# One fused RWKV and mixture-of-experts block: the expert-bias matmul over all 128 rows, and new engine orders

## The edit

The mask and the bias rows are widened from 16 to 128 rows. The rows of `be2` from 16 on are zeros, which VectorE copies there once at the start, before the bias is loaded into the first 16. The bias matmul then contracts over 128 rows, as the others do. The lists of all five engines and of the PSUM banks are written in another order, and three waits are added (in `bias_high`, `weigh` and `ln1_rstd`). The diff also defines copies of some GpSimd helpers on ScalarE and VectorE; no list calls them.

```diff
-        be2 = sb("be2", [2 * E, C], f32r)
+        be2 = sb("be2", [P, C], f32r)
...
-        mask = sb("mask", [2 * E, 2, 2 * NPAIR], f32r)
+        mask = sb("mask", [P, 2, 2 * NPAIR], f32r)
...
@@ tensor, pair_experts
-                    mul(ps, mask[:, b % 2, tile:tile + 1].to_broadcast([2 * E, P]), be2[:, :], start=True, stop=False)
+                    mul(ps, mask[:, b % 2, tile:tile + 1].to_broadcast([P, P]), be2[:, :], start=True, stop=False)
...
@@ tensor, order (start)
-            ranks(0); project_kv(1, 0); project_kv(1, 1); project_kv(1, 2); project_kv(1, 3); project_r(1, 0)
-            project_r(1, 1); y_transposes(0, 0); y_transposes(0, 1); h_transposes(2, 0); h_transposes(2, 1)
-            logits(2); h2_transposes(0, 0); h2_transposes(0, 1); project_kv(2, 0); project_kv(2, 1)
-            project_kv(2, 2); pair_transposes(0); project_kv(2, 3); h_transposes(3, 0); h_transposes(3, 1)
-            logits(3); pair_experts(0); y_transposes(1, 0); y_transposes(1, 1); pair_transposes(1); ranks(1)
+            ranks(0); project_kv(1, 0); project_kv(1, 1); project_kv(1, 2); project_kv(1, 3); project_r(1, 0)
+            project_r(1, 1); y_transposes(0, 0); y_transposes(0, 1); h_transposes(2, 0); h_transposes(2, 1)
+            logits(2); pair_transposes(0); h2_transposes(0, 0); h2_transposes(0, 1); pair_experts(0)
+            pair_transposes(1); pair_experts(1); pair_transposes(2); h_transposes(3, 0); h_transposes(3, 1)
+            pair_experts(2); logits(3); pair_transposes(3); project_kv(2, 0); project_kv(2, 1); ranks(1)
...
@@ scalar
             def bias_high():
                 act.wait_ge(be_loaded, 2 * 16)
-                act_fn(be2[:, :], be_raw, ACT.Identity, bias=0.0,
+                act.wait_ge(be_zeroed, 1)
+                act_fn(be2[0:2 * E, :], be_raw, ACT.Identity, bias=0.0,
...
@@ vector
                 nc.vector.memset(zeros, 0.0).then_inc(zeroed, 1)
+
+                dve.wait_ge(zeroed, 1)
+                copy(be2[:, :], zeros).then_inc(be_zeroed, 1)
...
             def weigh(u):
                 dve.wait_ge(ex_ready, u + 1)
+                from_zero(dve, hits_ready, (u + 1) // 2)
...
-                ts_(mask[:, par, :], owner[0:2 * E, :], vec[0:2 * E, V_ROW8:V_ROW8 + 1], None,
-                    ALU.is_equal).then_inc(route_own, 1)
+                ts_(mask[:, par, :], owner[:, :], vec[:, V_ROW8:V_ROW8 + 1], None, ALU.is_equal).then_inc(route_own, 1)
...
@@ gpsimd
             def ln1_rstd(u):
                 pool.wait_ge(ve1_ready, 2 * u + 2)
+                from_zero(pool, nrm_ready, u)
+                from_zero(pool, xn_ready, u)
...
@@ gpsimd, order (start)
-            make_xn(1); scale_h(1); make_d(0); xx_low(1); send_row(0, 0); send_row(0, 1); send_row(0, 2)
-            send_row(0, 3); send_row(0, 4); wkv_diff(0); ln1_rstd(2); wkv_gate(0); make_g(1); ln1_norm(2)
+            make_g(0); scale_h(1); send_row(0, 0); send_row(0, 1); send_row(0, 2); send_row(0, 3); xx_low(1)
+            make_d(0); send_row(0, 4); send_row(0, 5); send_row(0, 6); send_row(0, 7); send_row(0, 8)
```

More of the change, by code:

```diff
@@ L153, in rwkv_moe @@
         stored = [sem(f"stored{i}") for i in range(NZ)]
-        consts_ready, hi_split, lo_split, be_hi_ready, be_ready = (sem(n) for n in (
-            "consts_ready", "hi_split", "lo_split", "be_hi_ready", "be_ready"))
+        consts_ready, hi_split, lo_split, be_zeroed, be_hi_ready, be_ready = (sem(n) for n in (
+            "consts_ready", "hi_split", "lo_split", "be_zeroed", "be_hi_ready", "be_ready"))
         ln1_own, ve1_ready, r1_ready, nb1_ready = (sem(n) for n in (
@@ L307, in _ @@
[L307 to L316, removed]
@@ new lines, in _ @@
+            load_x_again(1); load_pair(23); store_pair(20); store_pair(21); store_pair(22); store_pair(23)
+            load_x(7); load_pair(24); load_pair(25); store_out(1); load_pair(26); load_pair(27); store_pair(24)
+            store_pair(25); load_pair(28); load_x_again(2); store_out(2); store_pair(26); load_pair(29)
+            store_pair(27); load_pair(30); store_pair(28); load_x_again(3); load_pair(31); load_pair(32)
+            store_pair(29); load_pair(33); store_pair(30); store_pair(31); load_pair(34); store_pair(32)
@@ new lines, in _ @@
+            store_out(3); load_pair(35); load_pair(36); store_pair(33); load_pair(37); store_pair(34); load_pair(38)
+            store_pair(35); load_pair(39); store_pair(36); load_pair(40); store_pair(37); load_pair(41)
+            store_pair(38); store_pair(39); load_pair(42); load_x_again(4); load_pair(43); store_pair(40)
+            store_out(4); load_pair(44); store_pair(41); load_pair(45); store_pair(42); load_pair(46)
+            store_pair(43); load_x_again(5); load_pair(47); store_pair(44); store_pair(45); store_out(5)
@@ new lines, in _ @@
+            pair_experts(12); hidden(0, 7); pair_transposes(13); values(0, 6); h_transposes(4, 1); project_r(3, 0)
+            hidden(1, 0); project_r(3, 1); logits(4); pair_experts(13); hidden(1, 1); pair_transposes(14)
+            values(0, 7); hidden(1, 2); pair_experts(14); pair_transposes(15); hidden(1, 3); values(1, 0)
+            pair_experts(15); y_transposes(3, 0); y_transposes(3, 1); pair_transposes(16); hidden(1, 4)
+            values(1, 1); pair_experts(16); project_kv(4, 0); project_kv(4, 1); pair_transposes(17); hidden(1, 5)
@@ new lines, in _ @@
+            receptance(1, 0); values(1, 2); pair_experts(17); hidden(1, 6); pair_transposes(18); receptance(1, 1)
+            h2_transposes(3, 0); h2_transposes(3, 1); values(1, 3); pair_experts(18); hidden(1, 7)
+            pair_transposes(19); values(1, 4); values(1, 5); values(1, 6); pair_experts(19); pair_transposes(20)
+            hidden(2, 0); h_transposes(5, 0); h_transposes(5, 1); project_r(4, 0); pair_experts(20)
+            pair_transposes(21); project_r(4, 1); logits(5); pair_experts(21); hidden(2, 1); project_kv(4, 2)
@@ new lines, in _ @@
+            project_kv(4, 3); ranks(2); hidden(2, 2); pair_transposes(22); values(1, 7); hidden(2, 3)
+            pair_experts(22); pair_transposes(23); values(2, 0); values(2, 1); hidden(2, 4); pair_experts(23)
+            project_kv(5, 0); project_kv(5, 1); project_kv(5, 2); hidden(2, 5); project_kv(5, 3); values(2, 2)
+            hidden(2, 6); values(2, 3); values(2, 4); hidden(2, 7); y_transposes(4, 0); y_transposes(4, 1)
+            values(2, 5); values(2, 6); receptance(2, 0); project_r(5, 0); h_transposes(6, 0); values(2, 7)
@@ new lines, in _ @@
+            hidden(3, 4); ranks(3); y_transposes(5, 0); y_transposes(5, 1); values(3, 1); hidden(3, 5)
+            pair_transposes(28); values(3, 2); values(3, 3); project_r(6, 0); hidden(3, 6); pair_experts(28)
+            h2_transposes(5, 0); h2_transposes(5, 1); project_r(6, 1); pair_transposes(29); values(3, 4)
+            hidden(3, 7); values(3, 5); pair_experts(29); pair_transposes(30); values(3, 6); values(3, 7)
+            hidden(4, 0); pair_experts(30); pair_transposes(31); hidden(4, 1); values(4, 0); pair_experts(31)
@@ new lines, in _ @@
+            hidden(4, 2); pair_transposes(32); values(4, 1); hidden(4, 3); receptance(4, 0); pair_experts(32)
+            project_kv(7, 0); receptance(4, 1); project_kv(7, 1); pair_transposes(33); hidden(4, 4)
+            project_kv(7, 2); values(4, 2); hidden(4, 5); pair_experts(33); pair_transposes(34); hidden(4, 6)
+            y_transposes(6, 0); y_transposes(6, 1); project_kv(7, 3); pair_experts(34); pair_transposes(35)
+            hidden(4, 7); values(4, 3); values(4, 4); values(4, 5); h2_transposes(6, 0); h2_transposes(6, 1)
@@ new lines, in _ @@
+            pair_experts(41); pair_transposes(42); hidden(5, 6); h2_transposes(7, 0); h2_transposes(7, 1)
+            values(5, 3); pair_experts(42); pair_transposes(43); hidden(5, 7); values(5, 4); pair_experts(43)
+            pair_transposes(44); hidden(6, 0); values(5, 5); values(5, 6); pair_experts(44); pair_transposes(45)
+            hidden(6, 1); values(5, 7); pair_experts(45); pair_transposes(46); hidden(6, 2); values(6, 0)
+            pair_experts(46); hidden(6, 3); pair_transposes(47); values(6, 1); hidden(6, 4); values(6, 2)
@@ L553, in _ @@
+            pair_experts(47); hidden(6, 5); values(6, 3); values(6, 4); hidden(6, 6); values(6, 5); receptance(6, 0)
+            hidden(6, 7); values(6, 6); receptance(6, 1); values(6, 7); receptance(7, 0); receptance(7, 1)
+            hidden(7, 0); hidden(7, 1); values(7, 0); hidden(7, 2); values(7, 1); hidden(7, 3); values(7, 2)
+            hidden(7, 4); values(7, 3); hidden(7, 5); values(7, 4); hidden(7, 6); values(7, 5); hidden(7, 7)
+            values(7, 6); values(7, 7)
         @block.scalar
@@ L670, in pair_out, with ln1_norm, make_xn, scale_h @@
                 act_fn(yp[:, 0:n * C], y_bank[:, 0:n * C], ACT.Copy).then_inc(yp_ready, 1)
+            def ln1_norm(u):
+                act.wait_ge(nb1_ready, 2 * u + 2)
+                from_zero(act, xx_hi_ready, u)
```

(107 more changed lines are left out.)

288 lines of the change are left out of this document (97 added, 191 removed), and 34 rows, old and new, of the table fills.

## What the kernel has to compute

```python
xn = layernorm(x)
# RWKV half
h = ln(xn, ln1_w, ln1_b)
xxx = h + (h - shifted(h)) * ts
k, v, r = xxx @ Wk.T, xxx @ Wv.T, sigmoid(xxx @ Wr.T)
x1 = xn + r * wkv(time_first, k, v)          # a recurrence along the 1024 rows
h2 = ln(x1, ln2_w, ln2_b)
xxx2 = h2 + (rolled(h2) - h2) * ts
attn = x1 + sigmoid(xxx2 @ Wcr.T) * (relu(xxx2 @ Wck.T) ** 2 @ Wcv.T)
# mixture of experts: 8 experts, each row goes to its best 2
gates = softmax(xn @ Wg + bg); top-2, normalised
expert_out = xn @ We[e] + be[e]
out = x + attn + sum over the two experts of gate * expert_out
```

## Where the time went without the edit

| | before |
|---|---|
| median of 3 runs | 599.93 us (595.67 to 600.32) |
| profiled execution | 594.21 us, span 592.3 us |
| TensorE (PE) busy | 481.7 us, 81% of the span |
| VectorE (DVE) busy | 443.0 us, 75% |
| GpSimd (POOL) busy | 353.3 us, 60% |
| ScalarE (ACT) busy | 324.8 us, 55% |
| chain that ended last | PE 70%, DVE 14%, issue 9%, ACT 3%, POOL 3%, DMA 1% |
| bias matmul (line 433) | 92 of them, mean 393 ns |
| expert matmuls (lines 438, 439, 440) | 184 of each, mean 350, 296 and 297 ns |

### Profiler output for the unedited kernel

The page is one execution under the profiler, slowest core; times in us unless marked ns, Lnnn a source line. Parts: engine busy times, 40 slices in busy tenths (PEclk is TensorE's granted clock), DMA queues, the critical chain, the costliest instruction groups (busy, mean ns, idle before and its releaser), DMA issues.

```text
span 592.3 us, 9013 instructions
## 1 busy us (share of the span) xinstructions
PE 481.7 (81%) x2816; PEld 410.7 (69%) x2816; DVE 443.0 (75%) x950; ACT 324.8 (55%) x483; POOL 353.3 (60%) x284
## 2 busy tenths in 40 slices
PE   0764441687899989999799849997979999999794
PEld 0653331576778968887688738895868888888683
DVE  3669968597777597968999998878734767683635
ACT  2483265455557856777357536672558645543241
POOL 3484987966773298556777863778550481514351
PEclk9986765676799999999899969997989999999898
DMA  8940212223323223443233313241521244533232
GB/s 296 369 146 18 97 37 80 71 85 130 116 99 99 72 64 108 137 147 108 85 130 107 90 36 108 72 142 46 187 90 63 89 151 145 169 91 107 62 107 71
DMA packets 50908, 65.52 MB, mean 111 GB/s; under 512 B 4256, under 2 KB 46128, under 8 KB 50352
## 3 DMA queue, kind: packets, MB, share of 16 engines
q1 hardware_dynamic: 44720, 48.17, 25.1%
q0 software_dynamic: 6144, 16.79, 9.1%
HBM read 34.27 MB, written 30.67 MB: 110 GB/s over the span
## 4 chain that ended last, share of the span: by engine, by line
PE 70%; DVE 14%; issue 9%; ACT 3%; POOL 3%; DMA 1%; SPq 0%; POOLq 0%; ACTq 0%; DVEq 0%
PE bank L438 7%; PE bank L433 5%; PE bank L470 5%; PE bank L452 5%; PE bank L453 5%; PE bank L471 5%; PE bank L454 5%; PE bank L472 5%; PE bank L439 4%; PE bank L440 4%; PE bank L416 4%; PE bank L355 3%; PE bank L356 3%; PE bank L357 3%; PE bank L348 2%
## 5 line engine op out<-in xcount | busy, mean ns | idle before, releaser
L1175 POOL DMA_INDIRECT ye<-yg,slot x64 | 71.3, 1115 | 51.1 <-issue 33.2
L1160 POOL DMA_INDIRECT xg<-xnr,slot x64 | 74.0, 1156 | 40.4 <-issue 29.0
L470 PE MATMUL bank<-w_hi,sq_hi 128*128 128x256 f32 x256 | 74.5, 291 | 2.8 <-DVE sq_lo L1028 2.8
L647 ACT ACTIVATE sq<-bank 128x512 f32<-128x512 f32 x64 | 38.2, 597 | 64.3 <-PE bank L454 61.6
L471 PE MATMUL bank<-w_lo,sq_hi 128*128 128x256 f32 x256 | 72.5, 283 | 0.0
L472 PE MATMUL bank<-w_hi,sq_lo 128*128 128x256 f32 x256 | 72.3, 282 | 0.0
L1026 DVE CAST sq_hi<-sq 128x512 fp32r<-128x512 f32 x64 | 35.6, 556 | 43.2 <-ACT sq L649 38.5
L438 PE MATMUL bank<-w_hi,xgT_hi 128*128 x184 | 64.4, 350 | 0.0
L355 PE MATMUL bank<-xx_hi,w_hi 128*128 128x512 f32 x96 | 45.0, 469 | 21.2 <-issue 15.6
L452 PE MATMUL bank<-x_hi,w_hi 128*128 128x512 f32 x128 | 53.7, 419 | 8.4 <-issue 8.4
L440 PE MATMUL bank<-w_hi,xgT_lo 128*128 x184 | 54.6, 297 | 0.0
(11 more groups left out here) (159 smaller groups left out, 1407.8 us busy)
## 6 DMA issues: line engine op xcount, KB each, us to landing
xp<-xg SPq DMA_DIRECT2D x44, 256.0 KB, 2.9
yg<-yp SPq DMA_DIRECT2D x44, 256.0 KB
xg<-yp SPq DMA_DIRECT2D x2, 2944.0 KB, 14.6
xb<-x SPq DMA_DIRECT2D x8, 512.0 KB, 3.6
ye<-x SPq DMA_DIRECT2D x8, 512.0 KB, 3.6
out<-z SPq DMA_DIRECT2D x8, 512.0 KB, 3.0
ye<-weights SPq DMA_DIRECT2D x2, 1024.0 KB, 6.8
z<-weights SPq DMA_DIRECT2D x1, 1280.0 KB, 8.3
```

Of the source, the lines that this page charges most:

```text
L470: mul(ps, hi, w_hi[:, col], start=(j == 0 and t % 2 == 0), stop=False, skip_group_check=True)
L1160: nc.gpsimd.indirect_dma_start(xg[b % 2], bass.IndirectOffsetOnAxis(slot[:, b % 2, n, t:t + 1], 0), xnu(2 * b + t // TU)[:, t % TU * C:(t ...
L1175: nc.gpsimd.indirect_dma_start(ye[:, n, t, :], None, yg[b % 2], bass.IndirectOffsetOnAxis(slot[:, b % 2, n, row:row + 1], 0)).then_inc(ye_ ...
```

## Timing with the edit

Run time went up by 1.0%.

The kernel became slower: 605.36 us median of 20 runs (601.16 to 611.71) against 599.13 us before (594.64 to 602.16), a ratio of 1.0101 with a 95% interval of 1.0072 to 1.0129. The profiled execution has a span of 608.1 us. Medians here are of all executions; the ratios leave out those in the chip's slower state, so that a ratio can differ a little from that of two medians.

The account below looks back on a forecast made before the run. From 160 us on TensorE was taken to set the time. From 599.9 us, 23 came off for the wide bias and 4 for the new orders, and 2 were left for new waits: 575 us, between 560 and 589 us.

Parts of the forecast that it names:

- The orders as a small gain: Three pairs ahead of unit 2's projections, where TensorE stood for 9.49 us: half comes back, 4 us.
- new waits: Waits that the new orders might bring, no place given: 2 us added to the forecast time.
- The bias: Bias matmul of each expert tile, 16 rows to 128: saves 0.31 us per tile, 28.5 us of TensorE over 92 tiles.
- Nine tenths of it on the path: After 160 us, about 82 tiles: of 25 us saved on TensorE, nine tenths shorten the kernel, about 23 us.
- The way to the other side: Pairs put forward delay unit 2's projections and the recurrence; first 160 us grow by 32 us, about 609 us; slower: 0.07.

## Review

### Why the prediction was wrong: the orders

**The main cause.** The new lists lose more than the wide bias gains. With the bias matmul widened and the old lists kept, the kernel took 587.0 us (ratio 0.980 to the kernel before); with the new lists and the narrow bias it took 627.4 us (1.047); with both, 605.4 us (1.010). So with the wide bias the new lists cost 605.4 - 587.0 = 18 us. Of the sum of the forecast, 599.9 - 23 - 4 + 2, the bias was worth 12 us and not 23, and the lists cost 18 us where they were to bring 2. Most of the 18 us comes from the calls up to 200 us: with the old lists to 200 us and the new ones after it the kernel took 592.1 us (ratio 0.990, 0.986 to 0.994), 13 us less than with the new lists throughout and 5 us more than with the old; with the new lists to 176 us and the old ones after it, it took 602.1 us. Putting only the new calls from 95 to 200 us into the old lists brought it to 609.6 us, but there TensorE stood for 22.7 us until the rows of the first pair came, a wait of 1.5 us in the kernel after, so that loss is not the same one.

**The orders as a small gain.** The prediction counted the new lists as 4 us to the good, half of a wait of 9.49 us ahead of unit 2's projections that three pairs would fill, and took off 2 us for new waits. This is the step that failed most, by 20 us and in sign. The pairs did move into the wait, but each of them is handed from TensorE to ScalarE, to VectorE and back, with waits of 2.75, 2.59 and 0.85 us; unit 2's projections went from 108.1 to 123.5 us. By 160 us both orders had done nearly the same TensorE work, 61.1 us at full clock after and 62.1 with the wide bias in the old lists. What differed was the work at hand: the old lists had opened the hidden matmuls of the second half by then, at 156.6 us, and mixed them with the pairs; the new ones opened them at 174.4 us. From 160 to 180 us TensorE did 8.0 us of work with the new lists and 19.8 with the old. The 11.7 us lost there were not made up in any later stretch. That the hidden matmuls opened late is not the whole of it: with their steps moved forward in the new lists, so that they opened at 163.3 us, the kernel still took 603.6 us.

**The wait was not TensorE's to fill.** Each engine did its list in order, so a call that is moved forward brings its own wait with it and makes all behind it wait too. In the kernel after, GpSimd's row sends stood ahead of a step of unit 2's recurrence, ScalarE's exponentials behind that step stood ahead of a pair, and TensorE, with that pair's experts next in its list, stood for 7.65 us. The second half's mix was held up by the same step and stood ahead of the pair on VectorE. With the start of unit 0 put back into the old order, so that its projections came 7.5 us earlier, the kernel took 606.9 us and gained nothing; in its trace four row sends stood ahead of unit 1's next step, and unit 1's projections came at 60.8 us where they came at 59.3.

**The clock took a part of it.** The granted clock from 150 to 180 us was 0.67 after and 0.94 with the wide bias in the old lists, a mixture of 2.4 GHz and its half, 1.2 GHz. TensorE spent 88.5 us of its busy time at the lower level after and 68.7 us with the old lists; the fall at 166.5 us, for one, came in the wait of 7.65 us. Of the 22.2 us between those two profiled spans, 12.0 are more idle time (140.68 and 128.65 us) and 10.1 more busy time for the same work (467.38 and 457.25), the clock's part.

**The bias.** That the matmul of 16 rows costs more than its place was right, but its price was too high. The prediction read 0.31 us a tile from one tile, 28.5 us over 92 tiles. At full clock TensorE saved 22.4 us with the old lists (445.3 to 422.9) and 21.0 with the new, 0.24 us a tile. One tile went from 1.21 to 0.83 us, since the gap ahead of the bias matmul can go as well; but over 128 rows too the step ahead of it often took 0.31 us and the one behind it 0.21, and the tiles took 1.01 us on the mean where they had taken 1.22. Why some of them keep these steps is not shown. The Trainium skill's page "TensorEngine Tiling (Array Packing)", section "Key Properties", says that a change of tiling mode drains TensorE. No run here shows whether 16 rows among 128 are such a change: steps of 0.21, 0.31 and 0.22 us stood around every 16-row matmul, but steps of 0.21 and 0.31 us are seen around some bias matmuls of 128 rows as well.

**Nine tenths of it on the path.** The prediction took 23 us of the bias gain through to the end, from TensorE's share of busy time. With the old lists 12 us of the 22 arrived, and TensorE's idle time rose from 110.6 to 128.6 us (some 5 us of that because the profiled execution before was faster than its median). The busy share of a stretch says how full the engine is, not what the others deliver: where they set the pace at a handover, TensorE only came sooner. In the slower new lists 22 us arrived, 627.4 to 605.4; there the clock gave some back, since TensorE spent 109.2 us of its busy time at the lower level with 16 rows and 88.5 with 128.

**The way to the other side.** The prediction named it: that the pairs put forward delay unit 2's projections and the recurrence, with 609 us. The delay is there, 15 us at the projections, and slower by over 1% had a chance of 0.07. It worked otherwise than told: by 160 us hardly any TensorE work was missing (1.0 us at full clock) where the first 160 us were to grow by 32, and the loss came at once after them, when work that had not been opened was wanted. That 609 us lies near the measured 605.4 is luck: a loss of 32 us less a gain of 23 stood in for one of 18 less 12.

**Left open.** Why the later lists cost 5 us by themselves is not shown; with the old lists to 200 us TensorE waited 22.4 us in 15 waits ahead of pairs' experts from 195 to 420 us, and 6.6 us in four with the old lists throughout, but less elsewhere (all its waits there are 29.1 and 23.3 us). The new lists also load ScalarE's tables eight times more, 10.3 us of that engine, six of these in the later part; worked out from the two traces, 6.4 us of table loads lie on the chain that ended last after, and 1.3 with the wide bias in the old lists. No run takes them out, so they are a rival for these 5 us and for some of the rest. Nor were the waits added in `weigh` and `ln1_rstd` timed alone; in the kernel with the old lists to 200 us they stand too, so there they and the later lists cost 5 us together. The losses of the parts do not add up to that of the whole. Exchanging one engine's whole list alone was not tried, since the lists wait for one another in their order.

### What to carry to other kernels

Here a matmul of 16 rows among matmuls of 128 lengthened its neighbours' steps too, and filling its operands with zeros to 128 rows gained 0.24 us a tile. Read such a gain from many tiles before and after: a single tile showed 0.38 us. With hand-ordered lists, filling a wait with work that has handovers of its own only moves the wait; look for what the moved call holds up, and put first the steps that open much work that waits for nothing. Two changes that come together are to be timed apart: here a gain of 2% in the kernel before lay under a loss of 3%.

### What the runs showed of the hardware that was not expected

GpSimd's layer norm of unit 0 took 3.74 us before and 6.30 us after, the same four instructions. With no VectorE split of a weight beside them they take as little as 2.16 us (unit 1 before, unit 2 after). After, VectorE splits two weights (it subtracts the high part to get the low one) beside it:

```profile
11.88 1.76 DVE L794 TENSOR_TENSOR w_lo<-z,w_hi 128x1536 fp32r<-128x1536 f32 x1 [0.46 <-ACT w_hi L560]
14.15 2.96 DVE L794 TENSOR_TENSOR w_lo<-z,w_hi 128x2560 fp32r<-128x2560 f32 x1 [0.51 <-ACT w_hi L560]
```

The excess of the layer norm after, 6.30 - 2.16 = 4.14 us, is near the 4.72 us of the two splits; before, with the first split alone (1.76 us), it was 3.74 - 2.16 = 1.58 us. With the second split moved behind it, in the kernel with the old start of unit 0, the layer norm took 3.75 us again. The Trainium skill's page "SBUF — State Buffer", section "Who interferes with whom", says that a VectorE instruction with two SBUF inputs contends with a GpSimd instruction that reads SBUF; the trace agrees. What the time costs is not shown: that kernel took 606.9 us, but in it the layer norm of unit 1 came beside other VectorE work and took 6.18 us, where it had taken 3.20.
